# The first pass of a four-layer GNN kernel: another order of the stages on TensorE, ScalarE and VectorE, and one PSUM copy moved from VectorE to ScalarE

### What does this kernel compute?

```python
x = _layernorm(x + _L0_gnn_ref(x, ...))   # SAGE, twice: relu(agg @ Wl + bl + h @ Wr)
x = _layernorm(x + _L1_gnn_ref(x, ...))   # attention, 3 relations, 4 heads
x = _layernorm(x + _L2_gnn_ref(x, ...))   # graph convolution
x = _layernorm(x + _L3_gnn_ref(x, ...))   # GIN with an MLP and batch norms
```

```python
h1 = relu(x @ Wr1 + bl1)
h2 = relu(h1 @ Wr2 + bl2)
y1 = centre(x + h2);       x1 = y1 * rstd(y1)
y2 = x1 @ own_mix + bbar;  x2 = y2 * rstd(y2)
y3 = x2 + b2;              x3 = y3 * rstd(y3)
```

### Which lines change?

TensorE's list now begins with the turns of x and h1; the mixed product stands in the middle, behind the turn of the own rows and ahead of the turn of the sources. The own rows are turned into B[5] in place of B[6]. ScalarE gets another order and the copy of the turned h1 out of B[7]. VectorE loses that copy, and its `scale_x1` and `scale_y2` go from lag 2 to lag 3.

```diff
 def mul_h1(g, h, b):
     pe.wait_ge(xt, g + 1)
-    clear(g, 1, (xdt, "e", 1, 1), (h2t, "n", 1, 0))
+    clear(g, 1, (h2t, "n", 1, 0))
...
 def mul_h2(g, h, b):
     pe.wait_ge(h1t, g + 1)
-    clear(g, 1, (xdt, "e", 1, 1), (h2t, "n", 1, 0))
+    clear(g, 1, (h2t, "n", 1, 0))
...
 def turn_d(g, h, b):
     pe.wait_ge(own_arrived[b], (h + 1) * 32)
-    clear(g, 1, (h2t, "n", 1, 0), (xdt, "e", 1, 0))
-    turn_e(B[6], XD[b], d_turned)
+    clear(g, 1, (joined, "e", 2, 0), (xdt, "e", 1, 0))
+    turn_e(B[5], XD[b], d_turned)

 def mul_a(g, h, b):
     pe.wait_ge(summed, g + 1)
-    clear(g, 2, (joined, "e", 2, 0))
+    clear(g, 2, (xdt, "e", 1, 1), (joined, "e", 2, 0))
     mul_e(B[5], AG[b], k.wl1[:, :], a_mul)
...
-run(pe, ("e", 1, turn_d), ("n", 1, turn_x), ("n", 2, mul_mix), ("n", 2, turn_h1), ("e", 1, turn_s),
-    ("n", 1, mul_h1), ("e", 2, rank), ("n", 1, mul_h2), ("e", 1, mul_b), ("e", 2, mul_a))
+run(pe, ("n", 1, turn_x), ("n", 2, turn_h1), ("e", 2, rank), ("n", 1, mul_h1), ("e", 1, turn_d),
+    ("n", 2, mul_mix), ("e", 1, turn_s), ("n", 1, mul_h2), ("e", 1, mul_b), ("e", 2, mul_a))

 # ScalarE
+def take_h1(g, h, b):
+    need(act, *gone(h1_out, h, b))
+    act.wait_ge(h1_turned, g + 1)
+    nc.scalar.activation(H1R[b][:, :], B[7][:, :], ACT.Copy).then_inc(h1r, 1)
...
-copy_d = on(XDT, B[6], d_turned, xdt, ACT.Copy, [b_mul])
-run(act, ("e", 4, relu_h), ("n", 4, spread(sp3, y3, tile_of(Y3))),
-    ("n", 2, relu_h2), ("n", 3, spread(sp2, y2, tile_of(Y2))), ("e", 1, copy_d),
-    ("n", 1, copy_x),
-    ("n", 2, spread(sp1, mixed, lambda b, j: B[2 + j // 2][:, (j % 2) * 2 * D:(j % 2) * 2 * D + D])),
-    ("n", 1, relu_h1))
+copy_d = on(XDT, B[5], d_turned, xdt, ACT.Copy, [b_mul])
+run(act, ("n", 2, relu_h2), ("n", 1, copy_x), ("n", 4, spread(sp3, y3, tile_of(Y3))), ("e", 1, copy_d),
+    ("n", 1, relu_h1), ("n", 2, take_h1), ("e", 4, relu_h), ("n", 3, spread(sp2, y2, tile_of(Y2))),
+    ("n", 2, spread(sp1, mixed, lambda b, j: B[2 + j // 2][:, (j % 2) * 2 * D:(j % 2) * 2 * D + D])))

 # VectorE
-def take_h1(g, h, b):
-    need(dve, *gone(h1_out, h, b))
-    dve.wait_ge(h1_turned, g + 1)
-    v.tensor_copy(H1R[b][:, :], B[7][:, :]).then_inc(h1r, 1)
...
-run(dve, ("e", 3, join), ("n", 2, add_y), ("n", 3, take_h1), ("n", 3, scale_x2),
-    ("n", 4, scale_x3), ("n", 3, add_y3), ("e", 1, total), ("n", 2, scale_x1),
-    ("e", 2, match), ("n", 2, scale_y2), ("e", 1, add_bias))
+run(dve, ("n", 2, add_y), ("e", 3, join), ("n", 3, scale_x1), ("n", 3, scale_y2), ("e", 1, total),
+    ("n", 4, scale_x3), ("e", 2, match), ("n", 3, scale_x2), ("n", 3, add_y3), ("e", 1, add_bias))
```

More of the change, by code:

```diff
@@ L1218, in match @@
                                   ).then_inc(matched, 1)
-                run(dve, ("e", 3, join), ("n", 2, add_y), ("n", 3, take_h1), ("n", 3, scale_x2),
-                    ("n", 4, scale_x3), ("n", 3, add_y3), ("e", 1, total), ("n", 2, scale_x1),
-                    ("e", 2, match), ("n", 2, scale_y2), ("e", 1, add_bias))
+                run(dve, ("n", 2, add_y), ("e", 3, join), ("n", 3, scale_x1), ("n", 3, scale_y2), ("e", 1, total), ("n", 4, scale_x3), ("e", 2, match), ("n", 3, scale_x2), ("n", 3, add_y3),
+                    ("e", 1, add_bias))
                 n = [0]
```

### What does the profiler show before the change?

How to read it: one execution, slowest core, us unless ns; L and a number is a source line. 1 busy time by engine, 2 the same in 40 slices (tenths; PEclk the granted TensorE clock), 3 DMA queues, 4 the chain that set the end, 5 groups by cost and what they waited for, 6 DMA issues and landing times. The chain is left out here.

```text
span 2922.2 us, 61506 instructions
## 1 busy us (share of the span) xinstructions
PE 2287.9 (78%) x12592; PEld 1690.7 (58%) x12592; DVE 2067.2 (71%) x5247; ACT 1753.3 (60%) x6849; POOL 1700.4 (58%) x1751
## 2 busy tenths in 40 slices
PE   1588888888887575599960799997888868888886
PEld 1266666666665565465540577776666645565654
DVE  6699999999999688789988555553777743333333
ACT  0378888888887476655530466765777734434443
POOL 1266666666674777577731122224666637777776
PEclk9599999999999799799985799998999978888888
DMA  1067777777776677655530367775666632222221
GB/s 34 24 207 238 239 240 241 240 239 238 237 239 226 169 202 196 168 138 146 145 83 0 102 203 212 206 204 162 198 205 200 207 81 68 70 70 71 71 71 53
DMA packets 579218, 463.37 MB, mean 159 GB/s; under 512 B 103985, under 2 KB 469416, under 8 KB 579130
## 3 DMA queue, kind: packets, MB, share of 16 engines
q1 hardware_dynamic: 534792, 374.84, 41.9%
q0 software_dynamic: 43904, 87.26, 11.6%
q10 hardware_dynamic: 462, 0.60, 0.1%
HBM read 233.63 MB, written 231.21 MB: 159 GB/s over the span
## 5 line engine op out<-in xcount | busy, mean ns | idle before, releaser
L961 POOL DMA_INDIRECT dn_XS<-x,dn_ends x196 | 194.8, 994 | 236.5 <-PE dn_bank L1061 146.9
L839 POOL DMA_INDIRECT gi_XS<-tab,gi_src_now x196 | 207.0, 1056 | 102.2 <-issue 59.0
L821 POOL DMA_INDIRECT gc_XS<-tab,gc_src_now x196 | 202.4, 1033 | 102.1 <-PE gc_bank L758 60.7
L961 POOL DMA_INDIRECT dn_XD<-x,dn_ends x196 | 223.2, 1139 | 60.2 <-issue 60.2
L2048 POOL DMA_INDIRECT out<-gi_OUT,gi_now x196 | 209.9, 1071 | 59.7 <-issue 58.8
L1040 PE MATMUL dn_bank<-pair_mix,dn_YT 128*128 128x256 f32 x784 | 194.8, 391 | 49.5 <-DVE dn_YT L1142 49.1
L876 ACT ACTIVATE dn_sp_square<-dn_Y 128x128 f32<-128x128 f32 x784 | 230.0, 296 | 1.6 <-DVE dn_Y L1163 1.3
L821 POOL DMA_INDIRECT s_XS<-tab,s_src_now x196 | 190.9, 974 | 56.3 <-issue 45.1
L821 POOL DMA_INDIRECT ga_XS<-tab,ga_src_now x196 | 186.1, 950 | 63.8 <-issue 54.5
L856 DVE TENSOR_TENSOR_SCAN gi_AG<-same,gi_AG,gi_MS 128x512 f32<-128x512 f32 (+1 forms) x48 | 61.7, 1285 | 198.9 <-ACT gi_MS L2145 198.9
L1040 PEld LDWEIGHTS dn_bank<-pair_mix,dn_YT 128*128 128x128 f32 x784 | 141.4, 190 | 86.7 <-issue 40.8
(11 more groups left out here) (403 smaller groups left out, 7839.0 us busy)
## 6 DMA issues: line engine op xcount, KB each, us to landing
dn_X<-x SPq DMA_DIRECT2D x98, 256.0 KB
tab<-dn_X1R SPq DMA_DIRECT2D x98, 256.0 KB, 3.3
tab<-dn_H1R SPq DMA_DIRECT2D x98, 256.0 KB, 3.4
tab<-dn_X2R SPq DMA_DIRECT2D x98, 256.0 KB, 3.7
tab<-dn_X3R SPq DMA_DIRECT2D x98, 256.0 KB
x_own<-dn_XD SPq DMA_DIRECT2D x98, 128.0 KB
tab<-dn_HR SPq DMA_DIRECT2D x98, 128.0 KB
s_XD<-tab SPq DMA_DIRECT2D x49, 256.0 KB
```

Source lines behind the costliest of these rows:

```text
L821: pool.indirect_dma_start(self.bufs[b][:, j * T:(j + 1) * T], None, self.table, bass.IndirectOffsetOnAxis(ap=self.now[b][:, j:j + 1], axis ...
L839: pool.indirect_dma_start(self.bufs[b][:, j * T:(j + 1) * T], None, self.table, bass.IndirectOffsetOnAxis(ap=self.now[b][:, j:j + 1], axis ...
L961: pool.indirect_dma_start(buf[b][:, j * T:(j + 1) * T], None, x, bass.IndirectOffsetOnAxis(ap=ends[b][:, j, which:which + 1], axis=0)).the ...
```

### How long did it take before?

| | before |
|---|---|
| median of the runs | 2931.38 us |
| the profiled execution | 2923.9 us |
| its span | 2922.2 us |
| PE / DVE / ACT / POOL busy, whole span | 78% / 71% / 60% / 58% |
| granted TensorE clock, whole span | 0.915 |
| DVE busy in 160 to 240 us of the span | 76.70 us of 80 |
| DVE busy in 880 to 920 us of the span | 38.33 us of 40 |
| DMA in 400 to 560 us | busy share 0.75, 241 GB/s |

### What happened to the run time?

Change in run time: +8.4%.

| | before | after |
|---|---|---|
| median of the runs | 2931.51 us | 3175.17 us (3172.02 to 3178.05) |
| ratio | | 1.0837, 95% interval 1.0816 to 1.0858 |
| span of the profiled execution | 2922.2 us | 3172.8 us |
| busy, whole span: PE / DVE / ACT / POOL | 78 / 71 / 60 / 58% | 75 / 63 / 57 / 53% |
| granted TensorE clock, whole span | 0.915 | 0.883 |

The kernel got 8.4% slower. The 98 scans of the first pass, read off the timeline, are 248.5 us further apart from first to last, and the span grew by 250.6 us: all of the loss is in that pass.

A forecast was written before the change was run, and what follows sets the result against it. VectorE was taken as the bound; 8.18 - 0.7 - 0.1 + 2.5 was given as 9.85 us a step, 1.65 us more over 98 steps, about 160 us: 3090 us, range 3050 to 3135 us.

The forecast's parts named there:

- VectorE sets the pace and loses 0.7 us: First pass: VectorE, busy 152.25 of 160 us, sets the pace; moving the h1 copy off it takes away 0.68 us a step.
- A stall of 2.5 us in each step: VectorE between scale_y2 and scan: stands still for mixed product 2.00 us, turn 0.38 us and handovers 0.1 us, about 2.5 us.
- The step of 9.85 us: One first-pass step, scan to scan: predicted to grow from 8.18 to 9.85 us, 1.65 us more, over 98 steps.
- 8.18 - 0.7 - 0.1 + 2.5: Old step, less the moved copy, less waits that the stall swallows, plus VectorE's stall; forecast as 9.85 us a step.
- The clock may fall in places and pull the range up: TensorE's busy share falls from 0.87 to about 0.72; a clock below 1.00 would lengthen the mixed product inside the stall.
- The other stages have slack: Outside the stall nothing else waits: the rest of TensorE's step fits in VectorE's remaining 7.4 us.
- The forecast's way to a faster kernel: Stall partly covered, ScalarE's 7.5 us sets the step, about 2868 us; faster by over 0.3% was given 0.06.

### Why the direction and the mechanism were right and the size was not

The main cause of the loss: in the new lists VectorE's scan stands directly behind scale_y2, and between the two lie, on TensorE, the whole mixed product (it must wait until scale_y2 has emptied the two PSUM banks that it writes) and the turn of the sources that the scan reads. VectorE stands still for 2.57 us a step (one pass through the lists) at full clock, and for up to 4.6 us at the low one. With that turn put ahead of the mixed product and the store of the h1 rows one step earlier, the otherwise unchanged kernel took 2873.0 us, ratio 0.9825, in place of 3175.2 us.

**VectorE sets the pace and loses 0.7 us.** The forecast took VectorE's 95% busy share as the bound of the step. As a reading of the kernel before it misses: with the copy alone moved to ScalarE the kernel took 2928.0 us, ratio 1.0014, though VectorE was busy 8 us less of 160. A loop over TensorE and VectorE holds 8.06 us of that step without the copy, so the freed time only became waiting. In the sum the 0.7 us did no harm: in the new order VectorE's work and the stall follow each other, and 10.0 - 2.57 leaves 7.4 us, as forecast, 7.1 us of it work and the rest small waits.

**A stall of 2.5 us in each step, because the mixed product and the turn lie between two neighbours in VectorE's list.** Right: 2.57 us in every step at full clock. The Trainium skill, "PSUM — Partial Sum Buffer", section "Engine vs sequencer instructions", says that matmuls start and complete in program order and that the queues of ScalarE and VectorE are strictly first in, first out. This trace agrees: the turn starts at 509.53, when the mixed product, 507.73 to 509.70, is at its last matmul. With the turn put ahead of the product it started at 508.35 and the product at 510.03, so there the turn's own inputs did not hold it.

**The step of 9.85 us.** Steps at full clock take 10.0 us. The forecast was 0.15 us short, about 15 us over the pass. A part of that is arithmetic: its terms, 8.18 - 0.7 - 0.1 + 2.5, make 9.88 us.

**The clock may fall in places and pull the range up.** This is the term that failed. The forecast saw that TensorE's busy share would drop and that the mixed product inside the stall would get longer, but gave it no number in the sum and too little room in the range. It hit 47 of 97 steps: in a part of each the granted clock was 0.50, the mixed product took up to 3.75 us in place of 1.97 us, and the step took 10.8 to 12.5 us. With idle TensorE time filled by matmuls that nothing reads, the clock stayed at 1.00, the steps took 10.0 us and the kernel took 3104.6 us, within the forecast range of 3050 to 3135 us; without them 3175.2 us. So about 70 of the 244 us lost are the clock's, and about 175 us are the stall at full clock, where 160 us were forecast. The Trainium skill, "TensorE: Matmul & The Clock Gate", section "HAM oscillation — how this bites in real kernels", describes matmul groups that wait for DMA between each other until the engine is throttled to half rate, so that the next group starts slow. The trace agrees in part: in about every second step the mixed product behind the idle time runs at half rate, but the idle time is 1.65 us ahead of the fast ones too.

**The other stages have slack.** This was true only behind the stall. ScalarE's copy of h1 waits 2.4 us a step for a store that SyncE issues behind the store of x1 of the same step. With that store alone moved a step earlier the kernel took 3175.9 us, no change; with the turn alone moved ahead of the mixed product it took 3071.6 us, because VectorE then waited about 2.1 us a step for what follows that copy on ScalarE. The forecast's way to a faster kernel, 2868 us if the stall were covered, could therefore not have come about: it needed both, and with both the kernel took 2873.0 us.

### What carries over to other kernels?

When stages are put into a new order, walk each pair of neighbours in the fullest engine's list and ask what the other engines must do between them: here 2.4 us of TensorE work, where the old order had four stages of VectorE's own between the one that releases that work (add_y) and the scan. When one wait is found, look at once for a second of like length in parallel: here taking away the one alone gave 104 us, the other alone nothing, and both 302 us. And where a stall contains TensorE work, price it at both clocks, since the idle time that the stall makes may bring the low one.

### What was not expected of the hardware?

- The clock did not fall steadily but in a pattern: mostly three or four steps at full clock, then three with stretches at half. It repeats over the whole pass.
- Extra matmuls made the kernel faster: about 2.1 us of them a step took it from 3175.2 to 3104.6 us.
- The share of busy time does not decide it alone. With the turn ahead of the mixed product TensorE was busy only 113.5 of 160 us, 71%, and the clock was 1.00; in the full-clock steps of the changed kernel it was busy 7.2 of 10.0 us, 72%, and the clock still fell in the steps that followed. Nor does the longest idle stretch of a step: it was about 1.65 us in both kernels. What tells the two apart was not tried and stays open.
